# Weights loaded in halves, first gate projections one turn later, and ternary weight preparation spread over more turns, in an eight-core retention and ternary feed-forward layer

**Profiler page.** One profiled execution on the slowest core, in us unless ns is written; L12 is line 12 of the kernel. 1 busy time (PEld: TensorE's weight loads), 2 busy tenths in 40 slices (PEclk: granted clock), 3 DMA queues, 4 the chain that ended last, 5 costly groups with the idle time before them and its releaser, 6 DMA issues. The chain is left out here.

```text
span 2337.5 us, 37843 instructions; the slowest of 8 cores (2325.5 to 2337.5 us)
## 1 busy us (share of the span) xinstructions
PE 2044.8 (87%) x11906; PEld 1042.6 (45%) x11906; DVE 1673.5 (72%) x2425; ACT 1288.4 (55%) x1887; POOL 459.2 (20%) x590
## 2 busy tenths in 40 slices
PE   0369999999999999887885269989999999999997
PEld 0135555455455455443442144434444444444554
DVE  0057777888888888777875357677877787787875
ACT  0247777666667667554543166556656565655541
POOL 0013323333332332323332200000000000000102
PEclk9889999999999999999997689999999999999998
DMA  9943554465455455454445310101221211111123
GB/s 164 153 118 122 150 158 151 131 176 147 144 161 153 143 159 157 122 151 126 118 139 159 124 47 15 46 12 46 47 53 46 55 45 46 46 37 36 37 55 72
DMA packets 94590, 237.61 MB, mean 102 GB/s; under 512 B 18089, under 2 KB 26537, under 8 KB 94139
## 3 DMA queue, kind: packets, MB, share of 16 engines
q1 hardware_dynamic: 69707, 176.46, 24.0%
q0 software_dynamic: 15472, 50.34, 13.5%
q10 hardware_dynamic: 9216, 8.39, 1.1%
HBM read 201.60 MB, written 50.34 MB: 108 GB/s over the span
## 5 line engine op out<-in xcount | busy, mean ns | idle before, releaser
L377 PE MATMUL PS<-WBIG,XT 128*128 128x512 bf16 x3072 | 737.1, 386 | 3.9 <-DMA WBIG<-wg 2.4
L1045 PE MATMUL PS<-XQF,WBIG 128*128 128x512 bf16 (+2 forms) x2304 | 494.0, 359 | 14.3 <-DVE A L1195 13.6
L1062 PE MATMUL PS<-WBIG 128*128 128x512 fp8e4 (+2 forms) x2112 | 495.4, 379 | 6.0 <-DVE WBIG L1201 6.0
L377 PEld LDWEIGHTS PS<-WBIG,XT 128*128 128x128 bf16 x3072 | 292.9, 99 | 308.9 <-issue 25.0
L1171 DVE SCALAR_TENSOR_TENSOR A<-PS,CW,A 128x510 f32<-128x510 f32 (+2 forms) x288 | 198.0, 687 | 192.6 <-ACT A L1104 192.4
L1045 PEld LDWEIGHTS PS<-XQF,WBIG 128*128 128x128 fp8e4 x2304 | 222.7, 98 | 244.4 <-issue 33.8
L1062 PEld LDWEIGHTS PS<-WBIG 128*128 128x128 bf16 (+2 forms) x2112 | 224.2, 107 | 234.7 <-issue 12.4
L1104 ACT ACTIVATE A<-PS,CB,CW 128x510 f32<-128x510 f32 (+2 forms) x288 | 209.2, 726 | 213.0 <-PE PS L1045 212.9
L463 PE MATMUL PS<-WBIG,OGT 128*128 128x512 bf16 x1024 | 244.9, 384 | 1.7 <-ACT OGT L583 1.4
L561 ACT ACTIVATE VT<-PS 128x512 bf16<-128x512 f32 x128 | 76.2, 595 | 250.1 <-DVE WT L754 209.0
L1195 DVE SCALAR_TENSOR_TENSOR A<-PS,CW,A 128x510 f32<-128x510 f32 (+2 forms) x288 | 198.5, 689 | 17.7 <-DVE A L1171 0.5
(11 more groups left out here) (120 smaller groups left out, 2679.8 us busy)
## 6 DMA issues: line engine op xcount, KB each, us to landing
WST<-w1t SPq DMA_DIRECT2D x64, 512.0 KB, 6.3
WST<-w2t SPq DMA_DIRECT2D x64, 512.0 KB, 5.4
XL<-x SPq DMA_DIRECT2D x32, 512.0 KB, 8.1
XS<-x POOLq DMA_DIRECT2D x32, 512.0 KB, 5.8
x1s<-XS SPq DMA_DIRECT2D x32, 512.0 KB, 4.7
FFO<-x1s POOLq DMA_DIRECT2D x24, 512.0 KB, 5.5
y<-FFO SPq DMA_DIRECT2D x24, 512.0 KB, 2.6
CTB<-cq SPq DMA_DIRECT2D x32, 256.0 KB, 3.3
```

The lines of the kernel that those rows point to most:

```text
L377: mm = t.matmul(bank(n % 3), XT[:, (b % 2) * D + c * 128: (b % 2) * D + (c + 1) * 128], W[:, c * wm + off:c * wm + off + 512], start=(c == ...
L1045: mm = t.matmul(hbank(st)[:, 0:n2], W1F[:, c * 4096 + k * 128: c * 4096 + (k + 1) * 128], xqf(w, c, 0, n2), start=(c == 0), stop=(c == 7))
L1062: mm = t.matmul(obank(o)[0:m, hf * 512:(hf + 1) * 512], ych(w, c, 128 * j, 128 * j + m), W2F[:, c * 1024 + hf * 512: c * 1024 + (hf + 1) * ...
```

**Old kernel.**

| | before |
|---|---|
| median of 3 runs | 2338.71 us (2338.05 to 2338.89) |
| profiled execution, its own time | 2339.1 us |
| its span, slowest core | 2337.5 us (cores 2325.5 to 2337.5 us) |
| busy: PE, DVE, ACT, POOL | 2044.8 (87%), 1673.5 (72%), 1288.4 (55%), 459.2 us (20%) |
| weight loads of TensorE (PEld) | 1042.6 us (45%) |
| moved by DMA | 237.61 MB, mean 102 GB/s |
| GB/s in the first four slices of 58 us | 164, 153, 118, 122 |

**Reference program.**

```python
def attn(x, Wq, Wk, Wv, Wg, Wo, g_norm_w):        # x is layer-normed, T=4096, D=1024, H=16
    q, k = rope(x @ Wq, x @ Wk)                   # 16 heads of 64
    v, g = x @ Wv, x @ Wg                         # 16 heads of 128
    # retention: per head a decaying state S (64 x 128), decay gamma_h, over chunks
    #   o = (q * dq) @ S + (q k^T * Dmat) @ v ;  S = gC * S + (k * dkv)^T v
    rms = o * rsqrt(mean(o * o, -1) + 1e-5) * g_norm_w      # per head, over 128
    return (rms * (g * sigmoid(g))).reshape(T, 2 * D) @ Wo

def ffn(x, w1, conv_w, conv_b, w2):               # hidden 4096
    # bit_linear: rows of x rounded to 8 bits; weight -> round(w / mean|w|) in {-1, 0, 1}
    h = bit_linear(x, w1)
    h = silu(depthwise_conv1d(h, conv_w, conv_b)) # 3 taps along T
    return bit_linear(h, w2)

x = x + layernorm(attn(layernorm(x), ...))
x = x + layernorm(ffn(layernorm(x), ...))
```

**Modification.** The V and G weights are loaded as two halves each, with a semaphore to each half. GpSimd issues three weight loads at first, and the others after the powers of the first and of the second layer norm. The gate groups of block 0 are projected in turn 0 instead of turn -1; the order in which the PSUM banks are used is kept in the table pj_n. The constants are issued after the first block of x; the conv weights and bias come as one packed 128 x 128 array, and the two zero rows as whole rows. The group norm weight is applied as the scale of ScalarE's copy of the transposed output, in place of the 16 VectorE multiplications of WO. No weight preparation is done in turns 0 and 1; turns 2 to 7 hold 32 abs, turns 8 to 15 the other 32, and the 64 tern steps are spread over turns 8 to 31. The second mean is taken in turn 16 instead of 24.

```diff
@@ -162,26 +164,52 @@
             return w1v[:, c // 4, (c % 4) * 1024:(c % 4 + 1) * 1024]
         return w2v[:, c - 32, :]
 
-    psteps = [("abs", c) for c in range(32)]
-    for c in range(32):
-        psteps += [("abs", 32 + c), ("tern", c)]
-    psteps += [("tern", 32 + c) for c in range(32)]
-    PPER = 128 // NB
-    IS = (NB // 4, 3 * NB // 4)
+    LEAD = 2 if NB >= 32 else 0
+    IS = (NB // 4, NB // 2)
+
+    def spread(total, turns, i):
+        j = i - turns[0]
+        return range(total * j // len(turns), total * (j + 1) // len(turns))
+
+    psteps = []
+    pslot = {}
+    for i in range(NB):
+        st_ = []
+        if LEAD <= i < NB // 4:
+            st_ += [(c, "abs", c) for c in spread(32, range(LEAD, NB // 4), i)]
+        if NB // 4 <= i < NB // 2:
+            r = spread(32, range(NB // 4, NB // 2), i)
+            st_ += [((c - r[0] + 0.5) / len(r), "abs", 32 + c) for c in r]
+        if NB // 4 <= i:
+            r = spread(64, range(NB // 4, NB), i)
+            st_ += [((c - r[0] + 0.5) / len(r), "tern", c) for c in r]
+        st_ = [(kind, c) for _, kind, c in sorted(st_)]
+        for pos in range(4):
+            part = st_[len(st_) * pos // 4:len(st_) * (pos + 1) // 4]
+            pslot[(i, pos)] = range(len(psteps), len(psteps) + len(part))
+            psteps += part
 
     def prep_steps(i, pos):
-        if not 0 <= i < NB:
-            return range(0)
-        n0 = PPER * i + pos * PPER // 4
-        return range(n0, n0 + PPER // 4)
+        return pslot.get((i, pos), range(0))
 
     def wst(n):
         return WST[:, (n % 3) * 1024:(n % 3 + 1) * 1024]
 
     proj_groups = [(WQ, 1024, 0, 0), (WQ, 1024, 512, 0), (WV, 2048, 0, 2),
                    (WV, 2048, 512, 2), (WK, 1024, 0, 1), (WK, 1024, 512, 1),
-                   (WV, 2048, 1024, 2), (WV, 2048, 1536, 2), (WG, 2048, 0, 3),
-                   (WG, 2048, 512, 3), (WG, 2048, 1024, 3), (WG, 2048, 1536, 3)]
+                   (WV, 2048, 1024, 3), (WV, 2048, 1536, 3), (WG, 2048, 0, 4),
+                   (WG, 2048, 512, 4), (WG, 2048, 1024, 5), (WG, 2048, 1536, 5)]
+
+    pj_n = {}
+    for i in range(-1, NB):
+        order = [(i + 1, gi) for gi in range(8)]
+        if i == 0:
+            order += [(0, gi) for gi in range(8, 12)]
+        if i >= 0:
+            order += [(i + 1, gi) for gi in range(8, 12)]
+        for key in order:
+            if key[0] < NB:
+                pj_n[key] = len(pj_n)
 
     W1F = WBIG[:, 0:16384].bitcast(F8)
     W2F = WBIG[:, 16384:32768].bitcast(F8)
...
@@ -205,10 +233,6 @@
     TB = ptB
 
     def attn_sync(s):
-        s.dma_start(out=IDENT, in_=din["ident"]).then_inc(d_const, 16)
-        s.dma_start(out=GN, in_=din["gnw"]).then_inc(d_const, 16)
-        s.dma_start(out=MSK, in_=din["mask"]).then_inc(d_const, 16)
-        s.dma_start(out=GC, in_=din["gc"]).then_inc(d_const, 16)
 
         def load_w(i, pos):
             for n in prep_steps(i, pos):
...
@@ -236,23 +260,16 @@
                         ).then_inc(d_tq, 16)
 
         load_x(0)
+        s.dma_start(out=IDENT, in_=din["ident"]).then_inc(d_const, 16)
+        s.dma_start(out=GN, in_=din["gnw"]).then_inc(d_const, 16)
+        s.dma_start(out=MSK, in_=din["mask"]).then_inc(d_const, 16)
+        s.dma_start(out=GC, in_=din["gc"]).then_inc(d_const, 16)
+        load_q(0)
         load_x(1)
-        load_q(0)
-        s.dma_start(out=CW[:].rearrange("p (c k) -> p c k", k=3),
-                    in_=din["cw"].rearrange("(c p) k -> p c k", p=128)
-                    ).then_inc(d_cw, 16)
-        s.dma_start(out=CB[:].rearrange("p (c one) -> p c one", one=1),
-                    in_=din["cb"].rearrange("(c p) one -> p c one", p=128),
-                    allow_slow_non_contiguous=True).then_inc(d_cw, 16)
+        s.dma_start(out=CWB[:], in_=din["cwb"]).then_inc(d_cw, 16)
         s.wait_ge(v_zr, 1)
-        s.dma_start(out=dxq[0:1, :].rearrange("r (c n) -> r c n", n=4),
-                    in_=SBB[0:1, 0:4].rearrange("r (one n) -> r one n", one=1
-                                             ).to_broadcast([1, D // 4, 4])
-                    ).then_inc(d_zr, 16)
-        s.dma_start(out=dxq[T + 1:T + 2, :].rearrange("r (c n) -> r c n", n=4),
-                    in_=SBB[1:2, 0:4].rearrange("r (one n) -> r one n", one=1
-                                             ).to_broadcast([1, D // 4, 4])
-                    ).then_inc(d_zr, 16)
+        s.dma_start(out=dxq[0:1, :], in_=SBB[0:1, :]).then_inc(d_zr, 16)
+        s.dma_start(out=dxq[T + 1:T + 2, :], in_=SBB[1:2, :]).then_inc(d_zr, 16)
         for i in range(-1, NB + 2):
             load_w(i, 0)
             load_w(i, 1)
...
@@ -292,13 +309,19 @@
         s.wait_ge(d_w1f, 16)
 
     def attn_gpsimd(g):
-        for k, (dst, src, w) in enumerate([
-                (WQ, din["wq"], 1024), (WK, din["wk"], 1024),
-                (WV, din["wv"], 2048), (WG, din["wg"], 2048),
-                (WO, din["wo"], 1024)]):
-            g.dma_start(out=dst.rearrange("p (c n) -> p c n", n=w),
-                        in_=src.rearrange("(c p) n -> p c n", p=128)
+        wsp = [(WQ, "wq", 1024, 0, 1024), (WK, "wk", 1024, 0, 1024),
+               (WV, "wv", 2048, 0, 1024), (WV, "wv", 2048, 1024, 2048),
+               (WG, "wg", 2048, 0, 1024), (WG, "wg", 2048, 1024, 2048),
+               (WO, "wo", 1024, 0, 1024)]
+
+        def load_weights(k):
+            dst, nm, w, lo, hi = wsp[k]
+            g.dma_start(out=dst.rearrange("p (c n) -> p c n", n=w)[:, :, lo:hi],
+                        in_=din[nm].rearrange("(c p) n -> p c n", p=128)[:, :, lo:hi]
                         ).then_inc(d_w[k], 16)
+
+        for k in range(3):
+            load_weights(k)
         g.wait_ge(v_init, 1)
         g.wait_ge(d_const, 64)
         for i in range(-2, NB + 2):
...
@@ -320,6 +343,11 @@
                 g.tensor_scalar(SA1[:, q + 16:q + 17], SA1[:, q + 12:q + 13],
                                 SA1[:, q + 15:q + 16], -1.0, op0=ALU.mult,
                                 op1=ALU.mult).then_inc(p_l1, 1)
+            if i == -2:
+                load_weights(3)
+            if i == -1:
+                for k in range(4, 7):
+                    load_weights(k)
             if has(i - 2):
                 b = i - 2
                 q = 20 * (b % 2)
...
@@ -517,31 +545,36 @@
                 kv(i, 1)
             if wb:
                 wo(i - 1, 0)
-            if pj:
+            if i == 0:
+                for gi in range(8, 12):
+                    proj(0, gi)
+            if pj and i >= 0:
                 proj(i + 1, 8)
             if wb:
                 wo(i - 1, 1)
             if pj:
                 t.wait_ge(v_qr, i + 2)
                 transp("q", i + 1, QR[:])
-                proj(i + 1, 9)
+                if i >= 0:
+                    proj(i + 1, 9)
             if wb:
                 wo(i - 1, 2)
             if ln:
                 t.wait_ge(a_ln1, i + 3)
                 transp("ln", i + 2, LNB[:])
-            if pj:
+            if pj and i >= 0:
                 proj(i + 1, 10)
             if wb:
                 wo(i - 1, 3)
             if pj:
                 t.wait_ge(v_kr, i + 2)
                 transp("k", i + 1, KR[:, ((i + 1) % 2) * D:((i + 1) % 2 + 1) * D])
-                proj(i + 1, 11)
+                if i >= 0:
+                    proj(i + 1, 11)
 
     def attn_scalar(s):
         def evac(b, gi):
-            n = 12 * b + gi
+            n = pj_n[(b, gi)]
             s.wait_ge(t_pj, n + 1)
             src = bank(n % 3)
             if gi < 2:
...
@@ -580,7 +613,10 @@
         def tev(kind, b, dst):
             s.wait_ge(t_tb, tbo[(kind, b)])
             src = PS[:, 3584:3585] if kind == "s" else TB
-            s.activation(dst, src, AF.Identity).then_inc(a_tb, 1)
+            if kind in ("g0", "g1"):
+                s.activation(dst, src, AF.Identity, scale=GN[:, 0:1]).then_inc(a_tb, 1)
+            else:
+                s.activation(dst, src, AF.Identity).then_inc(a_tb, 1)
 
         def prep(i, pos):
             for n in prep_steps(i, pos):
...
@@ -865,13 +908,6 @@
                 v.drain()
                 v.bn_aggr(SA2[:, q + 12:q + 14], SA2[:, q:q + 12]).then_inc(v_l2, 1)
             prep(i, 3)
-            if i == 0:
-                v.wait_ge(d_w[4], 16)
-                for c in range(16):
-                    mm = v.tensor_scalar_mul(WO[:, c * 1024:(c + 1) * 1024],
-                                             WO[:, c * 1024:(c + 1) * 1024],
-                                             GN[:, 0:1])
-                mm.then_inc(v_wo, 1)
 
     with nc.Block() as blk1:
         blk1.tensor(attn_tensor)
```

More of the change, by code:

```diff
@@ L58, in build_program @@
             ("wo", [2 * D, D], F32), ("gnw", [DV, 1], F32),
-            ("w1t", [D, DH], F32), ("cw", [DH, 3], F32), ("cb", [DH, 1], F32),
+            ("w1t", [D, DH], F32), ("cwb", [128, 128], F32),
             ("w2t", [DH, D], F32), ("cq", [T, 512], F32),
@@ L81, in build_program @@
```

(48 more changed lines are left out.)

**Outcome.** The edit saved 3.1% of the run time.

The changed kernel takes 2264.47 us (median of 4 runs, 2263.65 to 2265.8) against 2338.38 us before: a ratio of 0.9685, 95% interval 0.9668 to 0.9701, or 74 us less. The profiled execution took 2264.24 us; its span is 2262.7 us, on the slowest core, against 2337.5 us. PE is busy 2035.3 us (90%), DVE 1665.7, ACT 1298.0, POOL 448.5 us.

A forecast was written before the change was run, and what follows sets the result against it. The prediction took two attention stretches that leave TensorE idle or slowed as the bound, with bandwidth then bounding the first turn: 2338.7 - 68 (head) - 24 (late turns) = 2247 us, between 2212 and 2285 us.

The forecast's parts named there:

- The head: Attention stage up to the first turns: earlier powers and no long SyncE issues were to save 68 us in sum.
- The late part: Late attention turns: spreading the ternary steps was to save 24 us net, after losses in turns 8 to 23.
- The start of turn 0: First attention turn: was to start at about 66 us instead of about 134, giving 68 us.
- q, k and both halves of v are there at about 62 us, and turn 0 starts at about 66 us: First turn: bandwidth bounds it, with 8.4 MB of weights and 1.5 MB of x and tables at about 160 GB/s.
- The gate groups: Turn 0: the four gate groups moved into it were to take 4 x 1.9 = 8 us back.
- The last term: Head: vector scaling of WO and a clock with less idling to recover from were to give perhaps 8 us.
- if such a turn takes 35.5 us: Turns with 2.67 ternary steps: at this assumed time seven full late turns were to gain 7 x 8 = 56 us.
- The loss of turns 8 to 23: Sixteen turns before the late ones: 16 x 1.5 = 24 us lost, perhaps 8 more in turns 8 to 15.
- The strongest way to the other side: Turns 8 to 15: staged loads starve ScalarE, 43.5 us a turn; head gains only 30 us; 2356 us; slower 0.03.

**Why the prediction was right, and where its reasons were not.**

The forecast was 2247 us (2212 to 2285) and 0.95 for faster; measured were 2264.5 us, 74 us less instead of 92. The direction and the two places were right. The head (the time up to turn 1) was 16 us too large. The late part came out to a microsecond, but by luck: the reason given for the late turns was not the real one.

**The main cause of the gain** is two waits that went. In the first turns SyncE no longer stands in two long issues (33 us with these alone taken away), the loads and powers come in a better order, and no preparation stands beside the last weights: turn 1 is reached 52 us earlier. In the last eight turns, 53 us, ScalarE no longer waits for VectorE at the first of the turn's four places for preparation, with the attention copies behind it: with that one store moved and nothing else, such a turn fell from 42.3 to 36.7 us. Of these 105 us, 30 are given back in the turns between.

**The head, forecast 68 us, measured 52.** The prediction had three things: turn 0 starts 68 us earlier, the four gate groups moved into it take 8 back, and the vector scaling of WO and a better clock give 8.

- *The start of turn 0.* SyncE's two long issues (75.1 and 34.0 us) did hold the first turn: with these alone taken away the kernel before became 33 us faster (ratio 0.9858), with the powers of the first norm still at 64 us. What the earlier powers bring was tested only together with the halves and the later gates (14 us). The step that failed is "q, k and both halves of v are there at about 62 us, and turn 0 starts at about 66 us": turn 0 began at 79.8 us, and that is 14 us. The last half of V landed at 67.6 us, 5.6 us late, although the DMA moved more than forecast, 174 GB/s instead of 160: by then 11.8 MB had come and not the 9.9 that were counted. The queue of the weights had moved 9.0 MB, 0.6 more than q, k and v have (the first half of G, issued at 40.7 us, shared the line), and SyncE's queue 2.8 MB instead of 1.5 (a third block of x and K's tables, above all). How much of the delay each makes was not tested. From the last weight to turn 0 it then took 12 us and not 4. The last two V groups took 6.3 us instead of 3.8: the granted clock, 1.00 in 60 to 64 us, was 0.57 in their stretch, behind a wait of 3.59 us. The other 6 us are the three rounds of transposes behind them, with nothing to do between while ScalarE copies; the prediction had put them at nothing.
- *The gate groups* took about 6 us, not 8: the state copy of turn 0 comes 32 us behind the turn's start instead of 26. Some of that is clock: the turn's first group ran at 0.51 (3.6 us instead of 1.9).
- *The last term* came to 4.4 us (turn 1 took 31.6 instead of 36.0), and not from what was named: with the new spread alone, the WO scaling and the late start kept, turn 1 took 31.1 us. So the empty turns 0 and 1 give it, and no run shows a gain of the scaling.

The Trainium skill, Perfetto Trace Analysis, What "DMA-bound" means, says that where the issuing engine's sequencer track is solid DMA slices, the profiled window is descriptor generation and not data movement. The generation of their own pieces does not explain the long rows here: the conv weights, with as many pieces as the bias (75.1 us), were issued in 1.00 us, and the second zero row, of the same form as the first (34.0 us), in 0.59 us. That the movement has no part in them is not shown either: the conv weights landed only 95.3 us after their issue had begun and the bias 110.1 us, the packed load 20.5 us.

**What the head needs, and the prediction left out.** With the old preparation back (four staged loads in each of turns 0 and 1, and the late turns as before) the changed kernel gained 35 us only (ratio 0.9849): ScalarE stood 11.0 us before a staged piece that came beside the last weights. With these two turns empty and the late turns still as before it gained 52 us (0.9778). And the kernel before with SyncE's long issues gone and the new spread, but without halves, early powers and late gates, gained 60 us (0.9744). Added in this order, of the 74 us 33 come from SyncE's two issues, 27 from the spread with its empty turns on top, and 14 from the order of the weights, powers and gates; in another order the shares differ (the spread alone gained 28, the head without empty turns 35).

**The late turns, forecast 24 us, measured 24.6.** The forecast had 56 us for turns 24 to 30 and 32 us lost in the sixteen before; measured were 46 in turns 24 to 30, 7 more in turn 31, which the forecast had not counted, and 28 lost. Three misses cancel; that is luck. The 2 us that turns 2 to 7 lose were not in the sum. The step that was wrong is the reason: "if such a turn takes 35.5 us" had no working behind it; the prediction named the wait of ScalarE for VectorE, but as the price of every step, wherever it stands. By its own two readings (34.0 us with two ternary steps a turn, 43.5 with four) 2.67 steps on a straight line take 37.2 us, and the spread would then have lost some 7 us (7 x 6.3 gained, 16 x 3.2 lost). Measured were 35.8. A ternary step costs about 1 us of a turn (two take 34.6 us, and four with no store at the wrong place 36.7). The other 6 us are the place: a turn with four steps takes 42.3 us because one of them stands at the first of the turn's four places, where ScalarE waits 8 us for VectorE before it can issue the store, with the attention copies behind it, TensorE idles 4.8 us, and its clock falls to 1.2 GHz for the next groups (granted 0.50; a group took 3.6 us instead of 1.9). With that one store moved behind the copies and four steps still in the turn, a turn took 36.7 us and the kernel before became 2% faster (ratio 0.9804, interval 0.9735 to 0.9873), though its ScalarE still waited 8.0 us at the second place. With the steps of turns 16 to 31 of the changed kernel put at the first places, and not one more of them, a turn took 41 us and the whole gain was gone (1.0027). The new spread helps because it rounds in such a way that no ternary step falls on the first place.

The Trainium skill, PSUM — Partial Sum Buffer, Engine vs sequencer instructions, says that the queues of ScalarE, VectorE and GpSimd are strictly first in, first out. The trace agrees: in the kernel before, in a turn with four steps, ScalarE's copy of a V group had waited 8.33 us for VectorE's ternary step, which only the store ahead of it needed.

**The loss of turns 8 to 23.** Turns 16 to 23 take 1.3 us more with 2.67 steps than with two (forecast 1.5), and turns 8 to 15 2.2 us more (forecast 2.5 with the abs steps). The abs steps by themselves cost next to nothing: 5.3 of them in turns 2 to 7 took 33.8 us a turn, 4 took 33.4. What makes them dear in turns 8 to 15 was only read from the waits (ScalarE waits 56.8 us for VectorE ahead of abs pieces in 420 to 640 us), and not tested.

**The strongest way to the other side** (turns 8 to 15 starved to 43.5 us) did not come: they took 37.1 us.

**What to carry to other kernels.**

When an engine issues a store for another engine's result, look at what stands behind it in its own order: a wait of 8 us costs at most about 1 us a turn at one place of the loop and 6 us at another, and a change of schedule may help only by missing that place. Ask of a long DMA row whether it is issue or transfer before counting bytes, and when counting bytes for a first turn, count all that is in flight beside them, take the first groups at the lower clock, and look at what lies bare once work is moved out from between (here three rounds of transposes, 6 us). When a forecast comes out, see whether its reason did: here a single store's place did what was put down to the number of steps. Test parts of a change together as well as alone: here two empty turns brought the end of turn 1 forward by 18 us with the new head and by 4 without it.

**What the runs showed of the hardware.**

SyncE's issues with small pieces do not cost what they look like one by one. In the kernel before the conv weights (4096 pieces of 12 bytes) took 1.00 us, and the bias behind them (4096 pieces of 4 bytes) 75.1 us; the first zero row (256 pieces of 8 bytes) took 34.0 us and the second 0.59 us. The time to landing (size, us from the issue's begin) was long for the small pieces, in the kernel before and for the packed array after:

```profile
CW<-cw SPq DMA_DIRECT2D x1, 48.0 KB, 95.3
CB<-cb SPq DMA_DIRECT2D x1, 16.0 KB, 110.1
```

```profile
CWB<-cwb SPq DMA_DIRECT2D x1, 64.0 KB, 20.5
```

So a long issue row can be a wait for pieces issued ahead that are slow to move, and the price would then show one issue later than it is caused; these rows fit it, and what exactly was waited for no run here shows. Issued as whole rows the zero rows took 0.44 and 0.31 us. GpSimd stood 20.9, 38.2 and, in the changed kernel, 27.7 us before a further weight load was issued, with nothing in its program to wait for, so a weight load that is issued early may hold the powers behind it. An idle time of TensorE of 4.8 us was followed by a stretch at a granted clock of 0.50, in which a group of eight matmuls took 3.62 us instead of 1.89.

ScalarE's copy with a per-partition scale is dearer than the plain copy, before and after (duration ns min/median/max):

```profile
L583 ACT ACTIVATE OGT<-PS x64: 1013/1023/1045, 169.4 to 1306.0; 128x1024 bf16<-128x1024 bf16 x64
```

```profile
L617 ACT ACTIVATE OGT<-PS,SM x64: 1104/1115/1140, 119.4 to 1231.4; 128x1024 bf16<-128x1024 bf16 x64
```

It is 92 ns for each of 64 copies, 6 us of ScalarE in all. The Trainium skill, ScalarE: Activation LUTs, What ACT_TABLE_LOAD costs, gives about 93 ns for a pointer operand, and the trace agrees.
